# Softmax attention in a four-layer kernel: order of the stacks, place of the copied maxima, and statistics a batch ahead

## The edit

The projections go in the order keys 0, queries 0, keys 1, queries 1, so that keys 0 and queries 0 lie in different buffers of the parts; in the first batch the first maxima wait for these two only. In the batches the items put between the quads are spread: at most one projection or transpose in a half quad, the second query half at quad 6 (parts at quad 9) where it was at quad 4 (parts at 5). VectorE copies the turned maxima ahead of the parts of the same quad, and ScalarE issues their DMA in the middle of a quad. The statistics of the normalisation are taken at quad 14 of the batch before, and the inverse deviation with them; x is loaded batch by batch. ScalarE gets one small activation ahead of the first projection. The policy steps of the expert FFN in the last batch come one or two quads later. The diff, cut to its lines:

```diff
@@ -120,7 +120,7 @@
-        x_first_in, x_second_in, x_rest_in = sem("x_first_in"), sem("x_second_in"), sem("x_rest_in")
+        x_in = [sem(f"x_in{i}") for i in range(2)]
@@ -149,10 +149,10 @@
-        KEYS0, KEYS1, XT0, XT1, QUERIES0, QUERIES1, V0, V1 = range(8)
+        KEYS0, XT0, XT1, QUERIES0, KEYS1, QUERIES1, V0, V1 = range(8)
 ...
-        PROJ = ((KEYS0, False, 0), (KEYS1, False, 1), (QUERIES0, True, 0), (QUERIES1, True, 1))
+        PROJ = ((KEYS0, False, 0), (QUERIES0, True, 0), (KEYS1, False, 1), (QUERIES1, True, 1))
@@ -166,7 +166,8 @@
-        POLICY_AT = (1, 2, 3, 7, 9, 10)
+        POLICY_AT = (1, 2, 4, 8, 10, 12)
+        POLICY_PE_AT = (3, 5, 7, 11)
@@ -211,6 +212,10 @@
                                          parts[:, k % 2, part, :]).then_inc(stacked[k % 2], 16)
+
+            def fetch_x(bb):
+                sp.dma_start(x[:, bb * NT:(bb + 1) * NT, :], io["x"][bb].rearrange("(t p) d -> p t d", p=P)
+                             ).then_inc(x_in[bb % 2], 16)
@@ -240,7 +245,7 @@
             sp.dma_start(bo[:], io["bo"].to_broadcast([P, D])).then_inc(w_in, 16)
-            sp.dma_start(x[:, NT:2 * NT, :], io["x"][1].rearrange("(t p) d -> p t d", p=P)).then_inc(x_second_in, 16)
+            fetch_x(1)
@@ -248,7 +253,6 @@
                 stack(0, 0, k)
-            sp.dma_start(x[:, 2 * NT:, :], io["x"][2:].rearrange("b (t p) d -> p (b t) d", p=P)).then_inc(x_rest_in, 16)
@@ -258,6 +262,8 @@
                     mask_to_stack(b + 1, 1 - par, first)
+                if b + 2 < B:
+                    fetch_x(b + 2)
@@ -274,13 +280,14 @@
                     stack(b + 1, 1 - par, 1)
+                    stack(b + 1, 1 - par, 2)
+                sums_out(b, par, 0, first)
                 if not last:
-                    stack(b + 1, 1 - par, 2)
                     stack(b + 1, 1 - par, 3)
-                sums_out(b, par, 0, first)
 ...
-            batches(sp, batch)
+            for b in range(B):
+                batch(b, b % 2, b == 0, b == B - 1)
@@ -334,12 +341,14 @@
-            act.dma_start(x[:, 0:NT, :], io["x"][0].rearrange("(t p) d -> p t d", p=P)).then_inc(x_first_in, 16)
+            act.dma_start(x[:, 0:NT, :], io["x"][0].rearrange("(t p) d -> p t d", p=P)).then_inc(x_in[0], 16)
+            act.wait_ge(consts, 1)
+            nc.scalar.activation(sums[:, 0, 0:1], minus_half[:, 0:1], ACT.Identity)
             act.wait_ge(wk_in, 32)
-            project(0, 0), project(0, 1)
+            project(0, 0)
 ...
             act.wait_ge(w_in, 16 * 6)
-            project(0, 2), project(0, 3)
+            project(0, 1), project(0, 2), project(0, 3)
@@ -353,26 +362,27 @@
                                              ).then_inc(probs_ready, 1)
+                        if hh == 1 and u % NT == 2 and u < 12:
+                            neg_in(b, par, g + 1, d_item(b, first, f"neg{g + 1}"))
+                        if hh == 1 and u == 14 and not last:
+                            neg_in(b + 1, 1 - par, 0, d_item(b, first, "neg4"))
+                        if not last:
+                            {(0, 3): lambda: project(b + 1, 0),
+                             (1, 3): lambda: transposed(b + 1, 0),
+                             (2, 1): lambda: transposed(b + 1, 1),
+                             (3, 1): lambda: project(b + 1, 1),
+                             (4, 3): lambda: project(b + 1, 2),
+                             (6, 3): lambda: project(b + 1, 3),
+                             (11, 3): lambda: v_tiles(b + 1, 1 - par, 0),
+                             (12, 3): lambda: v_tiles(b + 1, 1 - par, 1)}.get((u, hh), lambda: None)()
 ...
                         sums_of(b, g - 1)
-                    if not last:
-                        {0: lambda: project(b + 1, 0),
-                         1: lambda: project(b + 1, 1),
-                         2: lambda: (transposed(b + 1, 0), transposed(b + 1, 1)),
-                         3: lambda: project(b + 1, 2),
-                         4: lambda: project(b + 1, 3),
-                         11: lambda: v_tiles(b + 1, 1 - par, 0),
-                         12: lambda: v_tiles(b + 1, 1 - par, 1)}.get(u, lambda: None)()
-                    if u % NT == 2 and u < 12:
-                        neg_in(b, par, g + 1, d_item(b, first, f"neg{g + 1}"))
-                    if u == 14 and not last:
-                        neg_in(b + 1, 1 - par, 0, d_item(b, first, "neg4"))
                     if last:
-                        if u == 5:
+                        if u == 6:
                             ffn.policy_hidden(act, 0)
-                        if u == 8:
+                        if u == 9:
@@ -448,24 +458,22 @@
             def prepare(bb):
-                invert_deviation(bb)
-                split(bb, 0, 0)
-                split(bb, 0, 1)
-                split(bb, 1, 0)
-                split(bb, 0, 2)
-                split(bb, 1, 1)
-                split(bb, 1, 2)
-                split(bb, 2, 1)
-                split(bb, 2, 2)
-                split(bb, 3, 1)
-                split(bb, 3, 2)
+                for k in range(4):
+                    if not PROJ[k][1]:
+                        split(bb, k, 0)
+                    split(bb, k, 1)
+                    split(bb, k, 2)
 ...
             pool.wait_ge(consts, 6)
+            invert_deviation(0)
             prepare(0)
+            invert_deviation(1)
 ...
                     prepare(b + 1)
+                    if b + 2 < B:
+                        invert_deviation(b + 2)
@@ -491,7 +499,7 @@
-                dve.wait_ge({0: x_first_in, 1: x_second_in}.get(bb, x_rest_in) if isinstance(bb, int) else x_rest_in, 16)
+                dve.wait_ge(x_in[bb % 2], 16 * (bb // 2 + 1))
@@ -527,7 +535,7 @@
                     if not is_q:
-                        dve.wait_ge(masked, bb * 2 + (k + 1))
+                        dve.wait_ge(masked, bb * 2 + (k // 2 + 1))
@@ -595,11 +603,15 @@
             centre(0)
-            for k in range(4):
+            for k in range(3):
 ...
                 part(0, k, 1)
+            normalise(1)
+            part(0, 3, 0)
 ...
                 maxima(0, v)
+                if v == 0:
+                    part(0, 3, 1)
@@ -616,23 +628,24 @@
                         split_maxima(b + 1, 0)
+                    if u % 4 == 1 and u < 12:
+                        rows_of_maxima(b, u // 4 + 1, d_item(b, first, f"neg{u // 4 + 1}"))
+                    if u == 13 and not last:
+                        rows_of_maxima(b + 1, 0, d_item(b, first, "neg4"))
 ...
                         if u == 0:
+                            centre(b + 1)
+                        if u == 1:
                             read_mask(b + 1)
-                            normalise(b + 1)
-                        elif u == 1:
-                            centre(b + 1)
-                        for k, at in ((0, 1), (1, 2), (2, 4), (3, 5)):
+                        for k, at in ((0, 2), (1, 3), (2, 5), (3, 9)):
 ...
                                 part(b + 1, k, 0)
+                        if u == 14 and b + 2 < B:
+                            normalise(b + 2)
 ...
                         invert_denominators(b - 1)
-                    if u % 4 == 1 and u < 12:
-                        rows_of_maxima(b, u // 4 + 1, d_item(b, first, f"neg{u // 4 + 1}"))
-                    if u == 13 and not last:
-                        rows_of_maxima(b + 1, 0, d_item(b, first, "neg4"))
@@ -734,7 +747,8 @@
                 if v % HC == 0 and s == 0:
-                    pe.wait_ge(stacked[v // HC], b * 192 + 192)
+                    for landed in stacked:
+                        pe.wait_ge(landed, b * 192 + 96 * (v // HC + 1))
@@ -836,16 +850,15 @@
                             weighted_values(b - 1, 1 - par, QUADS + u - PV_LAG)
-                    if not last:
-                        if u in (0, 1):
-                            project(b + 1, u)
-                        if u == 2:
-                            transpose_x(b + 1, 0)
-                            transpose_x(b + 1, 1)
-                        if u in (3, 4):
-                            project(b + 1, u - 1)
-                        if u in (11, 12):
-                            v_tiles(b + 1, u - 11)
+                        if not last:
+                            {(0, 1): lambda: project(b + 1, 0),
+                             (1, 1): lambda: transpose_x(b + 1, 0),
+                             (2, 0): lambda: transpose_x(b + 1, 1),
+                             (3, 0): lambda: project(b + 1, 1),
+                             (4, 1): lambda: project(b + 1, 2),
+                             (6, 1): lambda: project(b + 1, 3),
+                             (11, 1): lambda: v_tiles(b + 1, 0),
+                             (12, 1): lambda: v_tiles(b + 1, 1)}.get((u, half), lambda: None)()
@@ -858,8 +871,8 @@
                             pe.wait_ge(a_empty, B * A_ITEMS)
-                        if u in (2, 4, 6, 9):
```

(3 more changed lines are left out.)

## The program it belongs to

```python
qh = (layernorm(x) @ Wq.T + bq)  # 16 heads x 16
kh = (ctx @ Wk.T + bk); vh = (ctx @ Wv.T + bv)
score = einsum('bhqd,bhkd->bhqk', qh, kh) / sqrt(16)
score = where(kv_mask, score, -10000.0)
attn = softmax(score)
x = x + einsum('bhqk,bhkd->bhqd', attn, vh).reshape(B, Q, 256) @ Wo.T + bo
```

## The kernel as it stood

| | before |
|---|---|
| median of 3 runs | 1644.17 us (1636.02 to 1651.01) |
| the profiled execution, its own time | 1637.29 us |
| its span | 1635.5 us |
| mean granted TensorE clock | 0.945 |
| PE busy | 1436.1 us (88%) |
| DVE busy | 902.9 us (55%) |
| ACT busy | 800.4 us (49%) |
| POOL busy | 466.6 us (29%) |

### Its profile

The page is one execution under the profiler, slowest core; times in us unless marked ns, Lnnn a source line. Parts: engine busy times, 40 slices in busy tenths (PEclk is TensorE's granted clock), DMA queues, the critical chain, the costliest instruction groups (busy, mean ns, idle before and its releaser), DMA issues. The chain is left out here.

```text
span 1635.5 us, 20334 instructions
## 1 busy us (share of the span) xinstructions
PE 1436.1 (88%) x6938; PEld 684.1 (42%) x6938; DVE 902.9 (55%) x2129; ACT 800.4 (49%) x1458; POOL 466.6 (29%) x464
## 2 busy tenths in 40 slices
PE   3998999999899989999899999999981199999994
PEld 1222333323233324555333433343331177777773
DVE  2877787787778754545144434443526632332194
ACT  1365556565555662333587768776760021222250
POOL 3213032130303013235032123113201125555564
PEclk8799999999999999999999999999995599999997
DMA  8646062552607122116175477446615014454552
GB/s 143 138 66 86 24 90 55 68 70 43 86 23 88 25 62 73 52 52 100 29 91 77 75 87 102 74 78 78 99 31 184 23 25 117 138 145 130 143 171 76
DMA packets 130826, 135.64 MB, mean 83 GB/s; under 512 B 20574, under 2 KB 118246, under 8 KB 130726
## 3 DMA queue, kind: packets, MB, share of 16 engines
q1 hardware_dynamic: 121798, 120.33, 40.3%
q0 software_dynamic: 7920, 13.12, 3.7%
q10 hardware_dynamic: 1008, 0.92, 0.2%
HBM read 54.61 MB, written 24.64 MB: 48 GB/s over the span
## 5 line engine op out<-in xcount | busy, mean ns | idle before, releaser
L354 ACT ACTIVATE arena<-a_score 128x512 f32<-128x512 f32 x512 | 280.1, 597 | 193.2 <-PE a_score L765 192.3
L543 DVE TENSOR_REDUCE a_neg_max<-a_max 128x1 f32<-128x512 f32 x512 | 324.4, 682 | 87.2 <-PE a_max L744 84.8
L1774 ACT ACTIVATE c_probs<-c_score 128x512 f32<-128x512 f32 x512 | 268.2, 619 | 49.5 <-PE c_score L2061 48.7
L744 PE MATMUL a_max<-k_stack,q_stack 97*128 97x512 bf16 x512 | 205.1, 403 | 29.3 <-DMA q_stack<-a_parts 15.1
L765 PE MATMUL a_score<-q_stack,k_stack 100*128 100x512 bf16 x512 | 199.6, 393 | 16.8 <-DMA q_stack<-a_neg_rows 11.3
L2061 PE MATMUL c_score<-q_stack,k_stack 96*128 96x512 bf16 x512 | 153.9, 384 | 10.7 <-DMA k_stack<-c_parts 4.9
L2906 PE MATMUL e_ps_y<-d_w,e_hT 128*128 128x256 f32 x640 | 143.9, 386 | 4.6 <-DVE e_y L2785 3.7
L2659 ACT ACTIVATE e_hT<-e_ps_h,d_b 128x640 f32<-128x640 f32 x64 | 50.8, 793 | 192.0 <-PE e_ps_h L2891 192.0
L779 PE MATMUL a_pv<-arena,a_v_ones 128*32 128x512 f32 x1024 | 142.1, 629 | 0.2 <-ACT a_sums L335 0.2
L2891 PE MATMUL e_ps_h<-e_xT,d_w 128*128 128x320 f32 x512 | 141.3, 437 | 0.5 <-ACT e_xT L2652 0.5
L2075 PE MATMUL c_pv<-c_probs,arena 128*32 128x512 f32 x1024 | 138.0, 611 | 0.0
(11 more groups left out here) (420 smaller groups left out, 1984.7 us busy)
## 6 DMA issues: line engine op xcount, KB each, us to landing
d_w<-mw SPq DMA_DIRECT2D x16, 1024.0 KB, 8.9
k_stack<-a_parts SPq DMA_DIRECT2D x96, 128.0 KB, 4.5
q_stack<-a_parts SPq DMA_DIRECT2D x96, 128.0 KB, 6.5
k_stack<-c_parts SPq DMA_DIRECT2D x84, 128.0 KB, 6.1
q_stack<-c_parts SPq DMA_DIRECT2D x84, 128.0 KB, 7.5
q_stack<-fw SPq DMA_DIRECT2D x16, 512.0 KB, 3.9
a_ctxT<-ctxT SPq DMA_DIRECT2D x8, 512.0 KB, 3.7
a_values<-a_sums SPq DMA_DIRECT2D x128, 32.0 KB, 2.0
```

The lines of the kernel that those rows point to most:

```text
L354: nc.scalar.activation(probs[:, kc, hh, :], ps_score[hh % 2][:], ACT.Exp, scale=SCALE).then_inc(probs_ready, 1)
L543: nc.vector.tensor_reduce(neg_max[:, (v // HG) % 2, s, v % HG:v % HG + 1], ps_max[(4 * v + s) % MX_RING][:], AX.X, ALU.max, negate=True).t ...
L744: nc.tensor.matmul(ps_max[(4 * v + s) % MX_RING][:], q_stack[par][0:K_MAX, v, s * P:(s + 1) * P], k_stack[par][0:K_MAX, v, :], start=True, ...
L1774: nc.scalar.activation(probs[:, kc, hh, :], ps_score[hh][:], ACT.Sigmoid, scale=SCALE).then_inc(probs_ready, 1)
```

## A guess before measuring

TensorE was taken to bound the softmax attention, so only holes on its path and the clock behind them could be won: 8 + 8 + 5 + 4 = 25 us, taken as 23, giving 1621 us, range 1600 to 1641.

## Timing with the edit

Run time went down by 2.7%.

| | after | before |
|---|---|---|
| median | 1601.24 us (1598.15 to 1607.16, 4 runs) | 1644.24 us (1636.02 to 1651.01, 4 runs) |
| ratio after to before | 0.9731, 95% interval 0.9697 to 0.9764 | |
| the profiled execution, its own time | 1598.15 us | 1637.29 us |
| its span | 1596.4 us | 1635.5 us |
| mean granted TensorE clock | 0.951 | 0.945 |

The change makes the kernel 43 us faster (1644.24 - 1601.24). The predicted 1621 us is 20 us too high; the time lies in the range of 1600 to 1641 us, 1.2 us above its lower end.

What follows compares the result with a forecast made beforehand.

Steps and rivals of the forecast that it cites:

- the clock: TensorE's granted clock behind holes: 0.81 for 6 us, 1.1 us lost; fewer holes give back some 4 us.
- the holes in the batches: TensorE's waits in the attention batches: 8 us won on the copied maxima, perhaps 5 us on VectorE's maxima.
- the prologue: Before the first maxima matmul, which waits 15.1 us for queries 0: together 8 us, the surest term.
- queries 0 ahead of keys 1: Prologue: queries 0, second and in the other buffer of parts, no longer stands behind keys 1; 6.7 us go.
- early table load: Prologue: the 1.28 us table load, now ahead of the first projection, sits on the same chain.
- 8 of the 11.3 us for the copied maxima: Batches: TensorE waits 11.3 us in six holes; earlier copy and transfer, and spread stack transfers, win 8 us.
- 5 of the 14.2 us for VectorE's maxima: Batches: TensorE waits 14.2 us; moved statistics and single items per half quad win perhaps 5 us.
- The forecast's way to the other side: Late first expert weights and queries 1 colliding; two new 3 us holes a batch give about 1662 us; slower by over 1%: 0.07.
- the fourth group of maxima: Batches: queries 1 now collides with it, part of the feared way to about 1662 us.
- 2 us for time that would be waited for later: Whole kernel: of the 25 us sum, 23 taken, as some will be waited for at a later step.

## Review

### Why the time fell almost twice as far as predicted

The kernel got 43 us faster, 1644.24 to 1601.24 us, and the forecast was 23. The holes that it named closed in the main. But its sum had the clock and the holes in the batches too small and the prologue a little too large, it put the transposes and the policy steps at nothing, and it lacked one new wait. That the time still lies in the range is luck in part: two of the four runs were below its lower end of 1600 us.

**The main cause is the earlier copy of the negated maxima.** In six of the seven batches that prepare a next one, TensorE stood 1.7 to 2.35 us ahead of quad 8, as the maxima of that head group were copied late and their 12 KB transfer then queued with 128 KB stack transfers. With the earlier copy and its earlier issue put alone into the kernel before, it took 1621.83 us against 1641.42 (ratio 0.9874), and the wait for the copied maxima, 11.3 us, was gone from TensorE's list; the six batches between the first and the last gave 19.7 of the 29.2 us that they gave with the whole change. With both taken out of the kernel after, it took 1637.65 us, and that wait was 20.9 us. The second cause is that queries 1 moved away from the other stacks: alone in the kernel before 1622.67 us, with 15.3 us from the same batches; put back in the kernel after 1620.90 us, with 6.1 us of waits of VectorE for a buffer. Put in alone, the two can't be ranked by their times; that the copy comes first rests on the batches and on its removal, which in the new order of stacks leaves the transfer worse off than before. The two alone make 38 us together, but they overlap: each shrinks the same hole.

**The prologue** was counted at 8 us: 6.7 for queries 0 ahead of keys 1, 1.3 for an early table load. The first maxima matmul came 6.4 us earlier. The table load's share didn't show. Keys 0 came sooner (split at 15.66 us, before 16.15), but the projection of queries 0 reached ScalarE 3.6 us later, at 22.25 us in place of 18.67. Centring x took 2.33 us in place of 1.38: only the one of its four operations that ran beside GpSimd's multiplication by the mask was longer, 1.35 us in place of 0.41. And the four matmuls of that projection took 3.64 us, 0.91 each, where the next four took 1.88 and the kernel before needed 3.67 us for eight; why they were slow is not shown.

**The holes in the batches** were counted at 13 us: 8 of the 11.3 us for the copied maxima, 5 of the 14.2 us for VectorE's maxima. All of the 11.3 us went, and 9.3 of the 14.2; the seven holes of 0.7 us at the pair of transposes (4.8 us) went as well and weren't in the sum. Against that stood a wait that the forecast didn't have: TensorE waited 5.8 us more for ScalarE's exponentials, two holes a batch of 0.3 and 0.5 us, each behind a transpose or projection that ScalarE copies out inside the quad, ahead of them. In the six batches between the first and the last the idle time fell by 17.8 us.

**The clock is the term that was mis-sized most**: 4 us were forecast, from one stretch of 6 us at 0.81. In those six batches TensorE's busy time fell from 404.1 to 392.7 us with the same matmuls, 11.4 us. The forecast took one dip as the size of all; another batch had 0.91 over 76.7 us. The Trainium skill, TensorE: Matmul & The Clock Gate, section "HAM oscillation — how this bites in real kernels", puts the cost of a throttled stretch at its length times the share of the clock that is missing, and shows a kernel whose clock falls again behind each wait for a transfer. On the cost the trace agrees: the missing shares of the four batches below 1.00 make 0.02 x (71.9 + 71.5 + 71.9) + 0.09 x 76.7 = 11.2 us, the shares being rounded to 0.01, beside the measured 11.4.

**What was feared** didn't happen. The forecast's way to the other side was that the policy steps of the last batch, one or two quads later, would hold up the expert weights. In place of that TensorE's two holes at these steps, 2.4 and 1.4 us, went, and the last batch fell from 63.0 to 58.8 us: the move was a gain that the sum put at nothing, though no run has it alone. Queries 1 didn't collide with the fourth group of maxima: the wait for copied maxima is not in the list after. The sum also took off 2 us for time that would be waited for later: 1.4 us were given back behind the attention, besides the 5.8 us for the exponentials within it.

### What to carry over

Where a small transfer is needed soon, look at what is queued when it is issued: place the copy that feeds it ahead of longer work on its engine, and its issue ahead of the next block of large transfers. Price a hole of the bounding engine with the clock behind it, over all batches and not from one dip. Parts of a change in a fixed order of engines aren't independent: the statistics one batch early made the kernel 0.8% slower alone, and stood in the kernel that is 2.7% faster.

### What was not expected of the hardware

A 12 KB transfer on ScalarE's queue, with six or seven of 128 KB issued on SyncE's in the 7 us before it, was used 7.0 us after its issue in batch 3 of the kernel before (291.59 to 298.58 us), and 7.4 us with the earlier copy undone in the kernel after (291.29 to 298.65 us). By the packets in the trace of the kernel before, its last one ended 5.6 us behind the issue there, and 1.6 us in the last batch, where no stack is issued. Another issuing engine was no way round. The Trainium skill, DMA: Bandwidth & Descriptors, section "Issuing engines are not separate DMA queues", says that transfers of all issuing engines run on the same 16 DMA engines and interleave; these times agree with it.

The granted clock fell behind holes of 0.9 to 3.6 us, but not behind every such hole: in the kernel before, batch 6 had one of 1.96 us and kept 1.00, batch 5 had one of 2.35 us and fell to 0.91. With VectorE's order alone changed, a hole of 0.92 us ahead of quad 8 of batch 3 had a clock of 0.57 over the 4 us behind it. With holes of 0.7 to 1.1 us alone, three a batch, in the kernel before with the earlier copy, it stayed at 1.00 through six batches. So the length of a hole alone doesn't tell whether the clock falls.
